# Local attention: the output projection in one-pass products of two tiles, and rotations that read PSUM

## The diff under test

Per layer, `wo` is split into a high and a low fp32r part (ScalarE, GpSimd), and TensorE waits for both before its first step. Per tile, the normalised output `OT` is split likewise into a buffer for a pair of tiles (ScalarE rounds, GpSimd subtracts). `project_out` then runs once a step for a finished pair: in an even step for the first 128 output channels, in an odd step for the others, with 256 tokens and three products per group of rows. The residual addition follows it. The pair's second half of channels for the last two tiles comes behind the last step. The rotations read q and k in PSUM, the copies to SBUF are gone, and the squares on ScalarE come behind the rotations, the saved values and the staging of the next tile.

```diff
@@ TensorE
                 def project(t, r, first):
...
                             if c < 2:
+                                pe.wait_ge(rot_done, W(4, t - 1, 2 * c + 2))
                                 pe.wait_ge(sq_done, W(1, t - 1, 1))
...
                 def values(t, r, first):
                     if not first:
-                        pe.wait_ge(x_added, W(1, t - 1, 1))
+
+                        pe.wait_ge(x_added, W(1, t - 3, 1))
...
-                def project_out(t, r):
-                    pe.wait_ge(o_normed, W(1, t, 1))
-                    for c in range(KD):
-                        for k in range(4):
-                            last = mm(banks[:, 7, c * P:(c + 1) * P], wo_sb[:, k, c * P:(c + 1) * P], OT[:, k, :],
-                                      start=(k == 0), stop=(k == 3))
+                def project_out(t, c, pair):
+
+                    pe.wait_ge(o_low, W(1, t, 2))
+                    i = 0
+                    for k in range(4):
+                        for w, o in ((wo_hi, OT_hi), (wo_hi, OT_lo), (wo_lo, OT_hi)):
+                            last = mm(banks[:, 7, c * 2 * P:(c + 1) * 2 * P], w[:, k, c * P:(c + 1) * P], o[pair][:, :, k, :],
+                                      start=(i == 0), stop=(i == 11))
+                            i += 1
                     last.then_inc(wo_ready, 1)
...
-                    if de:
-                        project_out(s - 2, (r + 2) % 4)
+                    if de and (t0 is None or t0 >= 4):
+
+                        pe.wait_ge(o_normed, W(1, s - 2, 1))
+                        project_out(s - 4 - r % 2, r % 2, r // 2)
...
+                pe.wait_ge(wo_low, p + 1)
...
                 step(NT + 1, 1, False, False, True)
+                for c in range(KD):
+                    pe.wait_ge(x_added, W(1, NT - 4 + c, 1) + 1)
+                    project_out(NT - 2, c, 1)
@@ ScalarE
+                nc.scalar.activation(wo_hi, wo_sb, ACT.Copy).then_inc(wo_high, 1)
+                act.wait_ge(wq_low, p * 3 + 3)
...
-                    if a:
-                        for c in range(2):
-                            act.wait_ge(qkv_ready, W(3, s, c + 1))
-                            if t0 != 0:
-                                act.wait_ge(rot_done, W(4, s - 1, 2 * c + 2))
-                            nc.scalar.activation(QR[:, c * INNER:(c + 1) * INNER], banks[:, c, :], ACT.Copy).then_inc(qk_raw, 1)
...
                     if a:
-                        if t0 != 0:
-                            act.wait_ge(ss_done, W(4, s - 1, 3))
-                        nc.scalar.activation(SQ.rearrange("p (b n) -> p b n", b=2), banks[:, 0:2, :], ACT.Square).then_inc(sq_done, 1)
                         act.wait_ge(qkv_ready, W(3, s, 3))
                         nc.scalar.activation(V[:, r, :], banks[:, 2, :], ACT.Copy).then_inc(v_saved, 1)
                         if t0 is None or t0 + 1 < NT:
                             stage(s + 1, (r + 1) % 2)
+
+                        act.wait_ge(rot_done, W(4, s, 4))
+                        if t0 != 0:
+                            act.wait_ge(ss_done, W(4, s - 1, 3))
+                        nc.scalar.activation(SQ.rearrange("p (b n) -> p b n", b=2), banks[:, 0:2, :], ACT.Square).then_inc(sq_done, 1)
+                    if de:
+                        act.wait_ge(o_normed, W(1, s - 2, 1))
+                        if t0 is None or t0 >= 6:
+                            act.wait_ge(wo_ready, W(1, s - 4, 0))
+                        nc.scalar.activation(OT_hi[r // 2 ^ 1][:, r % 2], OT, ACT.Copy).then_inc(o_high, 1)
@@ VectorE
                 def rotate(t, r, c, first):
-                    dve.wait_ge(qk_raw, W(2, t, c + 1))
+                    dve.wait_ge(qkv_ready, W(3, t, c + 1))
...
-                    raw = QR[:, c * INNER:(c + 1) * INNER]
+                    raw = banks[:, c, :]
...
+                def x_add(t, c):
+                    dve.wait_ge(wo_ready, W(1, t + c, 1))
+                    cols = ds(tok(t) + 1, 2 * P)
+                    tt(XB[:, c, cols], banks[:, 7, c * 2 * P:(c + 1) * 2 * P], XA[:, c, cols], ALU.add).then_inc(x_added, 1)
...
+                        if t0 != 2:
+                            dve.wait_ge(o_low, W(1, t2 - 1, 1))
                         tt(OT.rearrange("p k n -> p (k n)"), banks[:, 7, :], RT, ALU.mult).then_inc(o_normed, 1)
...
-                    if de:
-                        dve.wait_ge(wo_ready, W(1, t2, 1))
-                        c = ds(tok(t2) + 1, P)
-                        tt(XB[:, :, c], banks[:, 7, 0:2 * P].rearrange("p (k n) -> p k n", k=KD), XA[:, :, c], ALU.add)\
-                            .then_inc(x_added, 1)
+                    if de and (t0 is None or t0 >= 4):
+                        x_add(s - 4 - r % 2, r % 2)
@@ GpSimd
                         if t0 is None or t0 + 1 < NT:
                             stage(s + 1, (r + 1) % 2)
+                    if de:
+                        wait_alone(pool, o_high, W(1, s - 2, 1))
+                        gt(OT_lo[r // 2 ^ 1][:, r % 2].rearrange("p k n -> p (k n)"), OT.rearrange("p k n -> p (k n)"),
+                           OT_hi[r // 2 ^ 1][:, r % 2].rearrange("p k n -> p (k n)").bitcast(F32), ALU.subtract).then_inc(o_low, 1)
+                    if a:
                         pool.wait_ge(ss_done, W(4, s, 2))
...
                 stage(0, 0)
+                wait_alone(pool, wo_high, p + 1)
+                gt(wo_lo, wo_sb, wo_hi.bitcast(F32), ALU.subtract).then_inc(wo_low, 1)
```

More of the change, by code:

```diff
@@ L111, in macaron @@
             pass
+        OUTS = 2 * INNER
+        with nc.sbuf_tensor("outs", [P, 3, OUTS], F32R) as outs:
+            pass
         layer_space = ctx.enter_context(nc.sbuf_tensor("layer_space", [P, SHARED_BY_LAYER], F32))
@@ L159, in macaron @@
         T2 = cut.take(2 * INNER)
-        QR = cut.take(2 * INNER)
+        out_lo1 = placed("out_lo1", cut.at, OUTS)
+        cut.at += OUTS
+        OT_hi, OT_lo = ([z.rearrange("p (t k n) -> p t k n", t=2, n=P) for z in zs] for zs in ((outs[:, 0], outs[:, 1]), (outs[:, 2], out_lo1)))
         SQ = cut.take(2 * INNER)
@@ L181, in macaron @@
         RT = cut.take(INNER)
+        wo_hi, wo_lo = (placed(f"wo_{part}", cut.at + i * (INNER // P) * D, INNER // P * D).rearrange("p (k n) -> p k n", n=D)
+                        for i, part in enumerate(("hi", "lo")))
+        cut.at += 2 * (INNER // P) * D
         LOCAL = SPACE - SHARED_BY_LAYER
@@ L287, in macaron @@
         rot_done = sem("rot_done")
-        qk_raw = sem("qk_raw")
         sq_done = sem("sq_done")
@@ L311, in macaron @@
         o_normed = sem("o_normed")
+        wo_high = sem("wo_high")
+        wo_low = sem("wo_low")
+        o_high = sem("o_high")
+        o_low = sem("o_low")
         wo_ready = sem("wo_ready")
@@ L881, in step @@
                         turn_r(s - 2)
-                        values(s - 2, (r + 2) % 4, t0 == 2)
+                        values(s - 2, (r + 2) % 4, t0 is not None and t0 <= 4)
                     if bc:
                         scores(s - 1, de)
-                    if de:
-                        project_out(s - 2, (r + 2) % 4)
+                    if de and (t0 is None or t0 >= 4):
+                        pe.wait_ge(o_normed, W(1, s - 2, 1))
+                        project_out(s - 4 - r % 2, r % 2, r // 2)
                 pe.wait_ge(attn_w, p * 16 * 9 + 16 * 9)
                 pe.wait_ge(kv_zero, p * 2 + 2)
+                pe.wait_ge(wo_low, p + 1)
                 for s in range(4):
@@ L1555, in local @@
                 step(NT + 1, 1, False, False, True)
+                for c in range(KD):
+                    x_add(NT - 2, c)
             def mlp_phase(p):
```

## The computation

```python
def _layer(x, wqkv, qs, ksc, wo, lg, lb, w1, b1, w2, b2):   # x: 2 x 2048 x 256, fp32
    h = shift_token(x)
    q, k, v = jnp.split(h @ wqkv, 3, axis=-1)               # 8 heads of 64
    q, k = l2norm(q) * qs, l2norm(k) * ksc
    q, k = rotary_xpos(q, k)
    o = local_attention(q, k, v)        # windows of 128; each looks at itself and the one before
    x = x + o.transpose(0, 2, 1, 3).reshape(b, n, INNER) @ wo   # INNER 512 -> 256
    ...                                                     # then a gated MLP
x = x + 0.5 * ffn(_layernorm(x))        # ffn: two such layers
x = x + causal_attention(_layernorm(x)) # 16 heads of 16
x = x + 0.5 * ffn(_layernorm(x))
```

## Where the time went without the edit

| | |
|---|---|
| median of 3 runs | 4227.96 us (4226.47 to 4231.45) |
| profiled execution | 4227.98 us, span 4226.2 us |
| busy: TensorE / VectorE / ScalarE / GpSimd | 91% / 66% / 59% / 32% |
| output projection (L869), TensorE matmul records | 2048 of 0.283 us recorded each |
| copies of q and k (L1217), ScalarE 128x512, 150 to 1100 us | 102 of 0.578 us |
| rotations (L1469, L1470), VectorE 128x512 | 0.680 and 0.683 us |
| VectorE 128x512 products that read PSUM (L1498) | 0.692 us |
| sum of the rotated halves (L1765), GpSimd 128x1024 | 2.36 us |
| scaling of k (L1775), GpSimd 128x512 | 1.04 us |
| scaling of the tables (L1545), VectorE, once a layer | 4.41 us |

### Its profile

One profiled execution on the slowest core, in us unless ns is written; L12 is line 12 of the kernel. 1 busy time (PEld: TensorE's weight loads), 2 busy tenths in 40 slices (PEclk: granted clock), 3 DMA queues, 4 the chain that ended last, 5 costly groups with the idle time before them and its releaser, 6 DMA issues. The chain is left out here.

```text
span 4226.2 us, 81841 instructions
## 1 busy us (share of the span) xinstructions
PE 3855.5 (91%) x26448; PEld 2741.4 (65%) x26448; DVE 2800.9 (66%) x6360; ACT 2475.8 (59%) x4925; POOL 1349.8 (32%) x1202
## 2 busy tenths in 40 slices
PE   5999989899989769999999999969998998999797
PEld 4888867688867643444444444348887676888675
DVE  3788845688854537777777677248886457888554
ACT  2777744577764222666666666737776445777542
POOL 1555511355531112111111111025554104555210
PEclk8999989999989986999999999999999999999898
DMA  4000010000000100000000000020000100000002
GB/s 140 1 0 0 0 49 0 15 1 0 0 7 0 43 0 3 3 3 3 3 3 3 4 3 4 1 95 1 0 0 7 41 0 15 0 0 0 8 0 80
DMA packets 43297, 57.00 MB, mean 13 GB/s; under 512 B 19824, under 2 KB 35008, under 8 KB 42304
## 3 DMA queue, kind: packets, MB, share of 16 engines
q1 hardware_dynamic: 43072, 54.16, 3.8%
HBM read 39.98 MB, written 12.59 MB: 12 GB/s over the span
## 5 line engine op out<-in xcount | busy, mean ns | idle before, releaser
L1675 DVE TENSOR_REDUCE arena<-banks 128x1 f32<-128x512 f32 (+3 forms) x1280 | 718.5, 605 | 308.7 <-PE banks L1058 156.4
L1243 ACT ACTIVATE local_space<-local_space 128x256 f32<-128x256 f32 x1024 | 601.3, 589 | 363.3 <-DVE local_space L1523 363.3
L1370 ACT ACTIVATE arena<-banks 128x1024 f32<-128x1024 f32 (+3 forms) x640 | 553.9, 894 | 278.3 <-PE banks L1106 145.8
L1058 PE MATMUL banks<-arena 96*128 96x512 bf16 (+3 forms) x1280 | 426.5, 368 | 38.9 <-ACT arena L1356 18.6
L1765 POOL TENSOR_TENSOR local_space<-local_space 128x1024 f32<-128x1024 f32 x128 | 301.8, 2358 | 355.5 <-DVE local_space L1470 355.5
L801 PE MATMUL banks<-wq_hi,ht_hi 128*128 128x512 f32 x768 | 318.9, 415 | 59.7 <-POOL ht_lo L1758 59.7
L1106 PE MATMUL banks<-arena 108*128 108x512 bf16 (+3 forms) x1280 | 352.0, 349 | 1.6 <-ACT arena L1370 1.2
L1058 PEld LDWEIGHTS banks<-arena 96*128 96x128 bf16 x1280 | 116.5, 98 | 364.3 <-DVE arena L1675 193.9
L1588 DVE SCALAR_TENSOR_TENSOR local_space<-banks,layer_space,local_space 128x512 f32<-128x512 f32 (+1 forms) x192 | 143.8, 749 | 292.3 <-ACT local_space L1291 182.9
L1771 POOL TENSOR_TENSOR local_space<-local_space,half_neg 128x8 f32<-128x8 f32 x128 | 210.9, 1648 | 394.7 <-DVE local_space L1533 380.5
L1518 DVE CUSTOM_DVE_ANT_0 local_space<-banks,const 128x256 f32<-128x256 f32 x800 | 291.9, 421 | 45.6 <-PE banks L862 43.9
(11 more groups left out here) (164 smaller groups left out, 8207.0 us busy)
## 6 DMA issues: line engine op xcount, KB each, us to landing
resid<-XB SPq DMA_DIRECT2D x2, 4098.0 KB, 12.4
layer_space<-in_tables SPq DMA_DIRECT2D x4, 2048.0 KB, 15.7
layer_space<-in_L_ffn_wqkv SPq DMA_DIRECT2D x4, 1536.0 KB, 10.9
XB<-resid SPq DMA_DIRECT2D x12, 512.0 KB, 7.6
layer_space<-in_L_ffn_w SPq DMA_DIRECT2D x8, 640.0 KB
arena<-in_L_attn_x SPq DMA_DIRECT2D x8, 512.0 KB, 5.0
out<-arena SPq DMA_DIRECT2D x8, 512.0 KB, 3.0
XB<-resid SPq DMA_DIRECT2D x4, 513.0 KB, 5.8
```

Source lines behind the costliest of these rows:

```text
L1058: last = mm(bank[:, 0:w], QT[own][0:KS, h, (4 * qb + r) * P:(4 * qb + r + 1) * P], KTc[own][0:KS, h, kc * BLK:kc * BLK + w], start=True, s ...
L1243: nc.scalar.activation(S[:, h, :], S[:, h, :], ACT.Exp, bias=NMX[:, h:h + 1], scale=RN[:, rn, h:h + 1], accum_out=SUM[:, h:h + 1]).then_in ...
L1370: nc.scalar.activation(PR[:, t % 2, 2 * hp:2 * hp + 2, 0:w], banks[:, 2 * hp:2 * hp + 2, 0:w], ACT.Exp, scale=CSCALE).then_inc(e_done, 1)
L1675: nc.vector.reduce_max(MXP[qb % 2][:, r * HG + h, kc:kc + 1], banks[:, bank_of(kind, it), 0:w], AX.X).then_inc(s1_max, 1)
```

## Expected

TensorE was taken to set the local attention's pace at 13.02 us a step: 4228 - 41 (steps) + 12 (layer-run ends) = 4199, lowered to 4195 us because mask steps may give something too; range 4172 to 4218 us.

## Measured

Run time stayed within half a per cent, up by 0.39%.

The changed kernel takes 4243.7 us (median of six runs, 4238.6 to 4249.6) beside 4228.9 us for the kernel before: ratio 1.0039, interval 1.0028 to 1.0050. It is 14.8 us slower; the forecast was 4195 us. The profiled execution took 4238.6 us, its span 4236.7 us.

The account below looks back on a forecast made before the run.

Parts of the forecast that it names:

- where it waits for VectorE anyway: Local attention step: GpSimd gets one subtraction, about 1.1 us, in a stretch where it waits for VectorE; engines should keep up.
- The splitting of the weights at the start hides behind the tables' scaling.: Start: splitting the weights was claimed to be hidden behind the tables' scaling; no time was added.
- 0.43 us less a step: Local attention, TensorE: 12 one-pass products (1.38 us) replace 8 four-byte products (1.81 us); 55 us over 128 steps.
- three quarters would count: Local attention: in every fourth step VectorE's mask copy may take the gain back, so 41 us of 55 us is counted.
- The pace of the products: New output projection on TensorE: one-pass products of 256 columns should take about 0.115 us each, 1.38 us for 12.
- small margin: Next tile's staged low half: there at 315.10, and TensorE will now want it near 315.5.
- About 3 us more: End of each layer run: last pair split and projected twice behind the last normalisation; 12 us for four.
- The rotations: Local attention step: VectorE's rotations keep their size, PSUM reads cost about what SBUF reads do; ScalarE loses two copies, gets one.
- The way to slower that the prediction named: 256-column products paced by 0.19 us weight loads: 0.47 us more a step, kernel about 4300 us; slower overall had 0.07.
- The mask copy that the prediction priced at 1.56 us: Every fourth local attention step: VectorE has a mask copy of 1.56 us more, where its loop with ScalarE may take the gain.

## Afterwards

### Why the prediction was wrong

**The main cause.** The prediction put the new GpSimd subtraction (the low half of the normalised output, once a step, that is once a tile of 128 tokens) into a stretch "where it waits for VectorE anyway", and counted no time for it. This step failed: GpSimd had the time, but VectorE paid. While the subtraction reads SBUF, a VectorE product whose two inputs both lie in SBUF doesn't proceed: the 128x4 product that makes the exponentials' bias took up to 1.28 us instead of 0.16 us and ended 0.02 us after the subtraction, in one step of four, and the exponentials and TensorE's turning of the probabilities slid with it. With this one subtraction moved behind GpSimd's other work of the step, where VectorE reads PSUM, the kernel took 4217.7 us instead of 4243.7 us: 26 us, more than the whole loss of 14.8 us against the kernel before. With fills in its place, which only write (and leave the low half out), the product kept its 0.16 us and the kernel took 4214.8 us.

The Trainium skill, "SBUF — State Buffer", section "Who interferes with whom", says that a VectorE instruction with two SBUF inputs contends with a GpSimd instruction that reads SBUF, not with one that only writes it, that the contention is an exclusive lock, and that the order of issue decides which of the two is blocked. The traces agree: all 88 products that started with more than 0.2 us of a subtraction still before them ended 0.02 or 0.03 us after it, the 36 that started inside fills took 0.16 or 0.17 us, and VectorE's operations that read PSUM took 0.68 us beside the subtraction as ever.

**"The splitting of the weights at the start hides behind the tables' scaling."** The same thing made this wrong: VectorE's scaling of the tables, with both inputs in SBUF, took 6.56 us beside GpSimd's subtraction of the weights instead of 4.41 us. Each layer run's first sum of squares came 3.3 to 3.7 us later. With the subtraction moved behind GpSimd's first step the scaling was back at 4.41 us and 2.14 us of the 3.3 us in the first layer run were gone; the kernel took 4237.7 us, 6 us less, a difference that the times alone don't separate from noise. The other 1.17 us are the squares, now behind the rotations: with the rotations' half of the change alone the first sum is just as late.

**"0.43 us less a step", of which three quarters would count, 41 us.** The prediction expected three steps in four to gain on TensorE, and the fourth, for which VectorE first makes a copy of the mask, to gain nothing. The pace of the products was right (0.12 us apart), and with GpSimd's two new subtractions moved out of the way three steps in four fell from 13.02 us to between 12.66 and 12.73 us, about 0.33 us. The fourth didn't stay as it was. With the rotations' half of the change alone, without the new projection, it took 13.32 us; with the whole change and both subtractions moved it took 13.84 us. There TensorE waits within the turning of the probabilities for ScalarE's late exponentials (0.55 us more than in the other steps, a median), then ahead of turning q and k (0.28 us more), and ahead of the next tile's first product (0.34 us more), where the view names GpSimd's staged low half, whose small margin the prediction had foreseen. So that step gave back 0.52 us of the 1.0 us that the three others gained. Four steps went from 52.36 us (rotations alone) to 51.89 us, 0.47 us instead of the 1.3 us counted. Over the 31 or so rounds of four that is about 15 us. (The steps as the change has them, with the subtraction in its way, take 52.44 us for four: no gain at all over the rotations alone.)

**"About 3 us more" at the end of each layer run.** The right mechanism, a little small: the last pair's rounding, subtraction and two projections one behind the other cost 4.02 us in three runs and 2.30 us in one, 14.4 us instead of 12.

**The rotations.** The prediction saw that ScalarE loses copies and gave that no gain. With the rotations' half alone (they read PSUM, the copies of q and k are gone, the old projection stays) the kernel took 4210.9 us, 16.4 us less than the 4227.3 us of the kernel before: the step behind the mask copy fell from 13.97 to 13.32 us, and the later squares cost 1.2 us at each layer start. In that step of the kernel before, TensorE turned q and k only after ScalarE's first copy of the turned probabilities, which stood behind the two copies of q and k; without them that wait was 0.6 us shorter. This is read from the timelines: in the run itself the squares were moved, too.

**The sum.** The rotations gain 16.4 us (the wait that they shorten, less the later squares); the new projection gains about 15 us in the steps and loses 14.4 us at the ends of the layer runs, so nothing is left of it (4212.0 us with both subtractions moved, 4210.9 us with the rotations alone); the two subtractions cost 26 and 6 us. That makes 15 us slower, and 14.8 us were measured. The total had to come out nearly so, since these kernels form a chain from the one before to the one after. What could have failed is that the two moves add (26 and 6 us, 31.7 us together), and that the traces show the projection's gain and loss to be of one size. Beside this the stretch from the second layer run's MLP end through the causal attention, which the change doesn't touch, was 4 to 6 us longer than in the kernel before in five of the six other profiled executions, with the old output projection too (6.35 us), and 0.8 us longer in the sixth. It isn't put down to the change, and its cause is open.

The way to slower that the prediction named, products paced by the recorded 0.19 us of their weight loads, did not occur: they start 0.12 us apart.

The trace of the kernel before had shown the effect already. The mask copy that the prediction priced at 1.56 us lies beside GpSimd's sum of the rotated halves and ends 0.15 us after it (timeline of the kernel before):

```profile
325.08 2.35 POOL L1765 TENSOR_TENSOR local_space<-local_space 128x1024 f32<-128x1024 f32 x1 [2.41 <-DVE local_space L1470]
325.43 0.69 DVE L1498 TENSOR_TENSOR local_space<-banks,local_space 128x512 f32<-128x512 f32 x1 [0.50 <-PE banks L847]
326.03 1.55 DVE L1503 COPY local_space<-const 128x256 f32 x1
```

And at the start of each layer run a 128x8 operation on SBUF alone took 1.82 us, with a usual length of 0.17 us, and ended 0.03 us after the same sum:

```profile
101.62 2.34 POOL L1765 TENSOR_TENSOR local_space<-local_space 128x1024 f32<-128x1024 f32 x1 [9.28 <-DVE local_space L1470]
...
102.17 1.82 DVE L1533 TENSOR_SCALAR local_space<-local_space 128x8 f32<-128x8 f32 x1
```

In all seven traces together 196 mask copies start between 0.70 and 0.97 us into that sum, and every one ends 0.15 or 0.16 us after it: the earlier it starts, the longer it is, from 1.53 to 1.81 us. That the mask copy is long for this reason is read from these places; no run took the sum away from it.

### What to carry to other kernels

Idle time of GpSimd was not free here: before work that reads SBUF is put there, look at which VectorE operations with SBUF operands alone fall into the same stretch, and put it beside those that read PSUM. Not all of the former were held up: products with two inputs, the mask copy and the 128x8 operation were, the sums of squares were not. Such a hold-up is not listed as a wait but stretches the operation's own length, so compare the mean, and the longest, of one small operation between two traces. And where a loop of four steps has one that another engine sets, count a gain on the bounding engine at most in the other three, look whether the fourth gives part of it back, and look for what would shorten that step itself.

### What the runs showed of the hardware that was not expected

- A VectorE product of 128x4 with both inputs in SBUF takes up to 1.28 us beside a GpSimd subtraction of 128x512 that reads SBUF, and 0.16 us beside GpSimd fills. A VectorE sum of 128x512 to 128x8 with its one input in SBUF took 0.67 us beside the subtraction, as elsewhere.
- The weights' subtraction on GpSimd took 2.89 us where it started beside VectorE's subtractions with both inputs in SBUF, and 2.37 us in its later place: GpSimd, too, can be the one that is held up.
- GpSimd's subtraction of 128x512 into fp32r took 1.29 us, its scaling of the same size in fp32 1.04 us; the prediction had put the subtraction at about 1.1 us.
- Eight GpSimd fills of 128x64, recorded at 0.15 us each, took 0.76 us together, since their records overlap.
